# Mask products of two attentions on quarters of the array, and each output bias added by one product

## The diff under test

A mask product of 128 rows by 512 columns in the first attention becomes two, on the 64 rows of group `g`, for each half `q` of the output's partitions. In the second attention the one mask row is held twice, on partitions 0 and 64, in a tensor of 128 partitions that is zero elsewhere, and each mask product reads the 64 rows of half `r`. The bias's three parts lie on partitions 0, 32 and 64 of one tensor, and one product with `three` (ones on those three partitions, else zero) adds them.

```diff
-def three_rows(dve, row, rest, rows, done, base):
+def three_rows(dve, row, rest, middle, rows, done, base):
...
     dve.wait_ge(done, base)
-    dve.tensor_copy(rows[:, 0, :], row).then_inc(done, 1)
+    dve.tensor_copy(rows[:], row).then_inc(done, 1)
     dve.wait_ge(done, base + 1)
-    dve.tensor_tensor(rest, row, rows[:, 0, :], ALU.subtract).then_inc(done, 1)
+    dve.tensor_tensor(rest[:], row, rows[:], ALU.subtract).then_inc(done, 1)
     dve.wait_ge(done, base + 2)
-    dve.tensor_copy(rows[:, 1, :], rest).then_inc(done, 1)
-    dve.wait_ge(done, base + 3)
-    dve.tensor_tensor(rows[:, 2, :], rest, rows[:, 1, :], ALU.subtract).then_inc(done, 1)
+    dve.tensor_copy(rows[32:64, :], rest[32:64, :]).then_inc(done, 1)
+    dve.tensor_copy(middle[64:96, :], rest[64:96, :]).then_inc(done, 1)
+    dve.wait_ge(done, base + 4)
+    dve.tensor_tensor(rows[64:96, :], rest[64:96, :], middle[64:96, :], ALU.subtract).then_inc(done, 1)
...
+    three = m.sb("three", [P, P], BF16)
...
-    filled, picked, gates_in, tanhs_done, counted, counts_copied = (
-        m.sem(n) for n in ("filled", "picked", "gates_in", "tanhs_done", "counted", "counts_copied"))
+    filled, picked, gates_in, tanhs_done, counted, counts_copied, three_made = (
+        m.sem(n) for n in ("filled", "picked", "gates_in", "tanhs_done", "counted", "counts_copied", "three_made"))
...
+    def three_vector(dve):
+        dve.memset(three[:], 0.0).then_inc(three_made, 1)
+        dve.wait_ge(three_made, 1)
+        for first in (0, 32, 64):
+            dve.memset(three[first:first + 1, :], 1.0).then_inc(three_made, 1)
...
     stage = Stage()
...
+    stage.three, stage.three_made, stage.three_vector = three, three_made, three_vector
...
-    bo = m.sb("bo", [1, D])
-    b_out, b_rest, b_rows = m.sb("b_all", [1, D]), m.sb("b_rest", [1, D]), m.sb("b_rows", [1, 3, D], BF16)
+    bo = m.sb("bo", [P, D])
+    b_out, b_rest = m.sb("b_all", [P, D]), m.sb("b_rest", [P, D])
+    b_middle, b_rows = m.sb("b_middle", [P, D], BF16), m.sb("b_rows", [P, D], BF16)
...
         sp.dma_start(w_og[:], a["attn_out"]).then_inc(w_og_in, 16)
-        sp.dma_start(bo[:], a["attn_bo"].rearrange("(o n) -> o n", o=1)).then_inc(w_og_in, 16)
+        sp.dma_start(bo[:], a["attn_bo"].rearrange("(o n) -> o n", o=1).partition_broadcast(P)).then_inc(w_og_in, 16)
...
+        c.three_vector(dve)
         for s in range(NT + LAGS):
             if s == 2:
...
-                dve.tensor_tensor(b_out[:], ps_out[0:1, 0:D], bo[:], ALU.add).then_inc(b_out_done, 1)
-                three_rows(dve, b_out[:], b_rest[:], b_rows, b_out_done, 1)
+                dve.tensor_tensor(b_out[:], ps_out[:, 0:D], bo[:], ALU.add).then_inc(b_out_done, 1)
+                three_rows(dve, b_out[:], b_rest, b_middle, b_rows, b_out_done, 1)
...
         for s in range(NT + LAGS):
             if s == 3:
-                pe.wait_ge(b_out_done, 5)
+                pe.wait_ge(b_out_done, 1)
...
             if s == 2:
                 pe.wait_ge(w_og_in, 32)
-                pe.matmul(ps_out[0:1, 0:D], bv, woT, start=True, stop=True).then_inc(bv_turned, 1)
+                pe.matmul(ps_out[:, 0:D], bv.broadcast_to([P, P]), woT, start=True, stop=True).then_inc(bv_turned, 1)
...
                 for g in range(2):
                     if t >= 1:
                         pe.wait_ge(below_done, 2 * t - 1 + g)
-                    pe.matmul(ps_s[g][:], c.ident_b[:],
-                              c.causal[:].rearrange("p (o n) -> p o n", o=1).broadcast_to([P, 8, S]),
-                              start=True, stop=True, skip_group_check=True)
+                    rows = slice(g * S, (g + 1) * S)
+                    for q in range(2):
+                        pe.matmul(ps_s[g][q * S:(q + 1) * S, :], c.ident_b[rows, rows],
+                                  c.causal[rows, :].rearrange("p (o n) -> p o n", o=1).broadcast_to([S, 8, S]),
+                                  start=True, stop=True, skip_group_check=True)
                 for q in range(2):
                     for g in range(2):
...
                 pe.matmul(ps_out[:, P:2 * P], oT[:, b, :], woT, start=True, stop=False)
-                for n in range(3):
-                    mm = pe.matmul(ps_out[:, P:2 * P], c.ones_b[0:1, :], b_rows[:, n, :], start=False, stop=n == 2)
-                mm.then_inc(out_made, 1)
+                if t == 0:
+                    pe.wait_ge(b_out_done, 6)
+                    pe.wait_ge(c.three_made, 4)
+                pe.matmul(ps_out[:, P:2 * P], c.three[:], b_rows[:], start=False, stop=True).then_inc(out_made, 1)
...
-    b_out, b_rest, b_rows = m.sb("b_out", [1, D]), m.sb("b_rest", [1, D]), m.sb("b_rows", [1, 3, D], BF16)
+    b_out, b_rest = m.sb("b_out", [P, D]), m.sb("b_rest", [P, D])
+    b_middle, b_rows = m.sb("b_middle", [P, D], BF16), m.sb("b_rows", [P, D], BF16)
...
-    mask_in = m.sb("mask_in", [1, 2 * NT, S], U8)
-    mask_row = m.sb("mask_row", [1, 2 * NT, S], BF16)
+    mask_in = m.sb("mask_in", [P, 2 * NT, S], U8)
+    mask_row = m.sb("mask_row", [P, 2 * NT, S], BF16)
...
-    LOADED, READY = 16 * 4, 6
+    LOADED, READY = 16 * 5, 9
...
     def sync(sp):
...
-        sp.dma_start(b_out[:], a["perc_bout"].rearrange("(o n) -> o n", o=1)).then_inc(w_in, 16)
-        sp.dma_start(mask_in[:], a["mask"].rearrange("(o b) n -> o b n", o=1)).then_inc(w_in, 16)
+        sp.dma_start(b_out[:], a["perc_bout"].rearrange("(o n) -> o n", o=1).partition_broadcast(P)).then_inc(w_in, 16)
+        for r in range(2):
+            sp.dma_start(mask_in[r * S:r * S + 1], a["mask"].rearrange("(o b) n -> o b n", o=1)).then_inc(w_in, 16)
...
     def prepare(dve):
+        dve.memset(mask_row[:], 0.0).then_inc(ready, 1)
         dve.wait_ge(w_in, LOADED)
...
         dve.scalar_tensor_tensor(qk_gain[:], columns[:, 4:5], D1 ** -0.5 * D1, columns[:, 5:6],
                                  ALU.mult, ALU.mult).then_inc(ready, 1)
...
-        dve.tensor_scalar(mask_row[:], mask_in[:], -FAR, FAR, ALU.mult, ALU.add).then_inc(ready, 1)
-        three_rows(dve, b_out[:], b_rest[:], b_rows, ready, 2)
+        dve.wait_ge(ready, 1)
+        for r in range(2):
+            half = slice(r * S, r * S + 1)
+            dve.tensor_scalar(mask_row[half], mask_in[half], -FAR, FAR, ALU.mult, ALU.add).then_inc(ready, 1)
+        three_rows(dve, b_out[:], b_rest, b_middle, b_rows, ready, 4)
...
                           start=(u == 0), stop=False)
-            for n in range(3):
-                mm = pe.matmul(ps_t[:, 0:P], c.ones_b[0:1, :], b_rows[:, n, :], start=False, stop=n == 2)
-            mm.then_inc(y_made, 1)
+            pe.matmul(ps_t[:, 0:P], c.three[:], b_rows[:], start=False, stop=True).then_inc(y_made, 1)
...
             for q in range(2):
...
                 for r in range(2):
-                    pe.matmul(scores[rows, r, :, context_of(q)], c.ones_b[0:1, 0:S],
-                              mask_row[:, 2 * t + q:2 * t + q + 1, :].broadcast_to([1, 2, S]),
+                    dims = slice(r * D1, (r + 1) * D1)
+                    pe.matmul(scores[rows, r, :, context_of(q)], c.ones_b[dims, 0:S],
+                              mask_row[dims, 2 * t + q:2 * t + q + 1, :].broadcast_to([D1, 2, S]),
                               start=True, stop=False, skip_group_check=True)
...
                 for q in range(2):
```

## What the kernel has to compute

```python
def block(x, ctx, mask):
    # 1: causal attention of layernorm(x) on ctx, 16 heads of 8
    score = jnp.einsum('bhtd,bhsd->bhts', qh, kh) / jnp.sqrt(8.)
    score = jnp.where(jnp.tril(ones), score, -jnp.inf)
    out   = softmax(score) @ vh
    x = x + jnp.tanh(g_xattn[0]) * (out @ wo.T + bo)
    # 2: mixture of experts, top 2 of 8, inner 512
    x = x + jnp.tanh(g_ffn[0]) * moe(layernorm(x))
    # 3: latents layernorm(x) attend to [ctx, latents], 16 heads of 64, q and k rms-normed
    sim = jnp.einsum('bhid,bhjd->bhij', qn, kn)
    sim = jnp.where(mask padded with ones for the latents, sim, -max)
    x = x + jnp.tanh(g_xattn[1]) * (softmax(sim) @ v @ Wout + bout)
    # 4: gated layer with weights rounded to three levels and inputs to 8 bits
    return x + jnp.tanh(g_ffn[1]) * ternary(x)
```

## Baseline

| what | us |
|---|---|
| time, median of 3 (391.17 to 425.41) | 391.84 |
| the profiled execution's own time | 392.7 |
| span of its slowest core (cores: 384.9 to 391.0) | 391.0 |
| PE busy in that span | 323.4 (83%) |
| DVE busy | 280.6 (72%) |
| ACT busy | 247.4 (63%) |
| POOL busy | 194.5 (50%) |

### Profiler output for the unedited kernel

One profiled execution on the slowest core, in us unless ns is written; L12 is line 12 of the kernel. 1 busy time (PEld: TensorE's weight loads), 2 busy tenths in 40 slices (PEclk: granted clock), 3 DMA queues, 4 the chain that ended last, 5 costly groups with the idle time before them and its releaser, 6 DMA issues. The chain is left out here.

```text
span 391.0 us, 9571 instructions; the slowest of 8 cores (384.9 to 391.0 us)
## 1 busy us (share of the span) xinstructions
PE 323.4 (83%) x3357; PEld 231.6 (59%) x3357; DVE 280.6 (72%) x698; ACT 247.4 (63%) x660; POOL 194.5 (50%) x231
## 2 busy tenths in 40 slices
PE   0889888512999999977699999999999999897652
PEld 0457466401677776434476677776877778666521
DVE  3678576886597777245657878889899988966463
ACT  1478777514566665034859896978989898874232
POOL 5568866314433310158645757858586464602120
PEclk9999898555899999998969999999999999998655
DMA  6522313481222250100000000000000000000000
GB/s 145 191 87 73 97 52 102 129 239 44 47 56 55 52 46 25 32 13 14 2 13 4 7 9 8 8 4 15 2 16 8 3 8 3 8 2 9 1 7 21
DMA packets 12228, 16.22 MB, mean 41 GB/s; under 512 B 1955, under 2 KB 9254, under 8 KB 12182
## 3 DMA queue, kind: packets, MB, share of 16 engines
q1 hardware_dynamic: 9718, 12.53, 11.1%
q0 software_dynamic: 1248, 2.56, 3.9%
q10 hardware_dynamic: 1216, 0.53, 0.5%
HBM read 13.05 MB, written 2.56 MB: 40 GB/s over the span
## 5 line engine op out<-in xcount | busy, mean ns | idle before, releaser
L1077 POOL TENSOR_TENSOR perceiver_rnorm<-perceiver_square_sums,half_pow 128x8 f32<-128x8 f32 x48 | 79.2, 1658 | 30.9 <-DVE perceiver_square_sums L1216 30.5
L1108 ACT ACTIVATE probs<-bank,perceiver_neg_peak 128x128 f32<-128x128 f32 x128 | 45.2, 369 | 3.0 <-DVE perceiver_neg_peak L1152 2.5
L1216 DVE TENSOR_REDUCE perceiver_square_sums<-perceiver_squares 128x8 f32<-128x512 f32 x48 | 31.5, 680 | 16.6 <-ACT perceiver_squares L1134 16.6
L1226 PE MATMUL bank<-w_h,perceiver_z_h 128*128 128x256 bf16 (+1 forms) x144 | 41.9, 291 | 1.7 <-DVE oT L1160 1.4
L1227 PE MATMUL bank<-w_l,perceiver_z_h 128*128 128x256 bf16 (+1 forms) x144 | 41.8, 290 | 0.0
L1228 PE MATMUL bank<-w_h,perceiver_z_l 128*128 128x256 bf16 (+1 forms) x144 | 41.7, 290 | 0.0
L836 POOL DMA_INDIRECT experts_rows_blk<-z_out,row_of x23 | 22.1, 962 | 36.6 <-PE bank L866 24.9
L1200 DVE SCALAR_TENSOR_TENSOR perceiver_qk_n<-perceiver_rnorm,bank 128x512 f32<-128x512 f32 x48 | 31.9, 681 | 7.7 <-POOL perceiver_rnorm L1077 7.4
L1134 ACT ACTIVATE perceiver_squares<-bank 128x512 f32<-128x512 f32 x48 | 27.7, 618 | 3.5 <-PE bank L1228 3.2
L1059 POOL DMA_INDIRECT perceiver_expert_y<-sorted_y,slot x16 | 15.9, 991 | 25.3 <-DMA sorted_y<-experts_rows_blk 21.7
L1108 ACT ACTIVATION_READ_ACCUMULATOR probs<-bank,perceiver_neg_peak 128x1 f32 x128 | 26.6, 207 | 0.0
(11 more groups left out here) (258 smaller groups left out, 914.6 us busy)
## 6 DMA issues: line engine op xcount, KB each, us to landing
attention_raw<-split_w SPq DMA_DIRECT2D x16, 480.0 KB, 3.4
sorted_y<-experts_rows_blk SPq DMA_DIRECT2D x23, 64.0 KB, 1.5
ternary_raw<-tern_w SPq DMA_DIRECT2D x1, 768.0 KB, 5.6
z_out<-z_rows SPq DMA_DIRECT2D x8, 64.0 KB, 3.0
perceiver_w_out<-perc_out SPq DMA_DIRECT2D x1, 512.0 KB
out<-xres SPq DMA_DIRECT2D x8, 64.0 KB, 1.5
experts_rows_blk<-z_out,row_of POOLq DMA_INDIRECT x23
ctx_rows<-ctx ACTq DMA_DIRECT2D x1, 320.0 KB, 6.1
```

What stands on the lines that cost most here:

```text
L1077: pool.tensor_tensor(rnorm[:, b], square_sums[:, b], c.half_pow[:, 0:8], ALU.pow).then_inc(rnorm_done, 1)
L1108: act.activation(probs[:, b, u], scores[:, u // 2, u % 2, :], ACT.Exp, bias=neg_peak[:, b, u:u + 1], accum_out=sums[:, b, u:u + 1]).then_i ...
L1216: dve.reduce_sum(square_sums[:, b], squares[:, b].rearrange("p (h d) -> p h d", d=D1), AX.X).then_inc(reduced, 1)
L1226: pe.matmul(out, s_h, w_h[:, cols], start=True, stop=False)
```

## Forecast, written ahead of the run

TensorE was taken to set the pace where the change acts. Savings of 3.8 + 0.9 + 2.1 = 6.8 us, less 1.2 us, left 5.6 us: likeliest 386.2 us, range 382.0 to 391.5.

## On the chip

Change in run time: -1.3%.

| | before | changed |
|---|---|---|
| median time, us (10 runs each) | 392.36 | 388.0 |
| ratio to before, 95% interval | | 0.987 [0.983, 0.991] |
| profiled execution: its own time | 392.7 | 384.09 |
| span of its slowest core | 391.0 | 382.4 |
| PE busy | 323.4 | 303.7 |

The change saved 1.3%, about 5 us. The same windows as the earlier trace rows, slowest core of the changed kernel: us, then busy us and instructions of PE, PEld, DVE, ACT and POOL, granted clock, DMA share, GB/s.

The account below looks back on a forecast made before the run.

Parts of the forecast that it names:

- TensorE sets the pace of the second attention, so what it sheds comes off almost whole.: Second attention: TensorE busy 39.0 of 40 us at full granted clock, so its savings should shorten the kernel almost whole.
- Mask products on quarters save 0.06 to 0.17 us a step; 3.8 us were taken.: Second attention: four mask products start scores 0.23 us later; on quarters 0.06 to 0.17 us; 32 steps save 2 to 5.4.
- The second bias loses two of three products, 0.9 us.: Second attention's bias: two of three products go in each of eight tiles, 16 x 0.057 = 0.9 us.
- In the first attention 60% of 3.5 us come off, 2.1 us.: First attention, eight tiles: masks save 2.1 us, bias 1.4 us; of these 3.5 us, 60% counted, 2.1 us.
- 1.2 us are taken off for chains and for a longer preparation.: VectorE, ScalarE chains and preparation grown by a clearing and two small VectorE steps reduce the 6.8 us gain to 5.6.
- The way to the other side that was named, quarters that do not overlap: First attention's masks double, 0.53 to 1.06 us per tile (4 us); second gains nothing, preparation costs 1 to 2; near 396.

## Afterwards

### Why the total came out as predicted and three of its terms did not

The prediction was 386.2 us with a range of 382.0 to 391.5, against a measured 388.0 (0.987 of before, about 5 us). **The main cause of the gain is the new form of the second attention's mask products: 64 rows each, as the score products behind them have, on four quarters of the array.** That part alone took the kernel before from 392 to 385.75 us, a ratio of 0.982 [0.978, 0.986]. A load that came with the first attention's bias took 3.5 us back. The near hit is luck in part: errors of opposite sign met.

- *TensorE sets the pace of the second attention, so what it sheds comes off almost whole.* This step missed. Each step of the stage shed 0.21 us of TensorE's program (0.83 to 0.62). In 24 of the 32 steps, at full clock on every core of both kernels, this is 5.0 us, of which 3.4 came off (128.5 to 125.1 us); TensorE's idle time in them rose from 3.9 to 6.8 us, mostly in waits for VectorE's and ScalarE's results. With the mask part alone the whole stage became 6.0 us shorter (185.0 to 179.0 us), but that holds less time at the lower clock too, 6.9 us of the stage and not 11.3. The prediction had no term for the clock; why the clock fell for less time is not shown.
- *Mask products on quarters save 0.06 to 0.17 us a step; 3.8 us were taken.* The mechanism was the smaller part of it and the size too small. From the first mask product to the first score product it was 0.23 us and is 0.08, within the bounds. What was missed is that the untouched score products got 0.06 us faster too, and that lying side by side is not the reason for most of it. With mask products of one row, spread over both halves of the array, a step's way was 0.78 us, not 0.62, and the kernel took 390.75 us. In the 24 steps at full clock having one shape with what follows is worth 2.0 us and lying side by side 1.5 us. The Trainium skill, "TensorEngine Tiling (Array Packing)", Key Properties, states that a change of tiling mode drains TensorE, and the trace agrees with 0.60 us against 0.54 for the same sixteen score products; that it is a drain was not isolated.
- *The second bias loses two of three products, 0.9 us.* Nearly: the stage takes 179.0 us with the mask part alone and 177.8 with the whole change. Hardly any of these 1.2 us lies in the 24 steps at full clock (125.2 and 125.1 us); there TensorE waited instead. They lie in the last steps and behind them, where a core also spent 0.8 us less at the lower clock.
- *In the first attention 60% of 3.5 us come off, 2.1 us.* The products themselves shed about what was forecast in a tile, the masks 0.29 us (0.53 to 0.24) where 0.27 was forecast and the bias 0.12 us (0.27 to 0.15) where it was 0.18. The measured loop of the stage gave 1.4 us (40.4 to 38.9 us), but most of that went with the granted clock (0.923 to 0.942). On cores at full clock throughout the loop it was 0.5 us (38.1 to 37.5 us), so the step that failed is the share of 60%: TensorE's waits for ScalarE and VectorE took up most of what it shed. The granted clock of 0.86 between 20 and 78 us of the kernel before was not counted either, since all that TensorE did not work there was taken for waits. With the first attention's mask products at full width again, and the bias loaded as one row, the loop took 37.7 us at full clock against 37.6 with quarters, though TensorE's way was 0.34 us longer in each of the loop's five sets of mask products. So the quarters gave 0.1 us there. The other 0.4 us are left to the bias's single product, which was not tried alone.
- *1.2 us are taken off for chains and for a longer preparation.* The preparation cost nothing that shows: from the first attention's last output product to the second's first mask product it was 112.8 us before and 112.3 after. What did cost was in the diff and had no term: the first attention's bias became 128 reads of one address, queued ahead of x. The second tile's statistics began at 12.1 us, not 8.9, and the load alone made the kernel before 3.5 us slower (ratio 1.009 [1.006, 1.012]); with the bias loaded as one row and spread by a product, the changed kernel took 383.76 us (0.978 [0.976, 0.981]).

The total held because the masks' gain, undersized by 3.3 us (3.8 against 7.1), met a missing loss of 3.5 us; the smaller errors partly made up for each other. The way to the other side that was named, quarters that do not overlap, did not occur: the first attention's mask products went from 0.53 to 0.24 us a tile.

### What to carry to other kernels

When small products alternate with large ones on TensorE, count the changes of shape as well as the products: mask products of 64 rows of which 63 are zeros beat products of one row at the same places (388.0 against 390.75 us), where their neighbours have 64 rows. Time saved in an engine's program is worth what the stage lets through, here two thirds in a stage where TensorE was busy for 39 of 40 us; test it by span, and on stretches with the same granted clock. Spread a small vector over the partitions with a product of ones, not with a load of one address ahead of urgent loads in the queue; this was worth 3.4 us. Loading it behind them was not tried.

### What the runs showed of the hardware that was not expected

- A load of 128 rows of 512 bytes from one address took 5.0 to 9.1 us from issue to landing over the cores of two kernels, and the 128 KB queued behind it 6.4 to 12.4 us, where these 128 KB took 5.5 to 7.9 us before. Behind the same number of bytes from 128 addresses they took 4.9 to 8.3 us.
- The sixteen 64x64 float32 products behind a mask take 0.60 us start to start when one-row products precede them and 0.54 us when 64-row products do. In the first attention the eight 64x64 float32 products of 512 columns took 1.02 us behind full-width products and 0.96 behind quarters.
- Four 64x64 bfloat16 products of 512 columns on four quarters delay the next product by 0.24 us; two full-width ones of the same length by 0.53.
- The loop of the first attention took 38.1 us on each of four cores, in three kernels with the old products, whose granted clock was 1.00 in all of it, and 41.8 to 42.1 us on cores with 0.88, with the same products. Two kernels are compared well only on cores with the same clock in the stretch.
